# One score sum copied by ScalarE into another sum's bank, so that TensorE makes three products onto it

### What is the reference?

```python
output = x @ weight                       # V
q, k   = x @ wq, x @ wk
alpha  = maximum(q @ k.T, 0) * (adj != 0)
alpha  = softmax(alpha, axis=1 of (batch, n, m))    # over n
y      = x + alpha @ output
result = (y - mean(y)) / sqrt(var(y) + 1e-5)
```

### Which lines change?

ScalarE no longer stores P1 to SBUF: it copies it from sum1 into the bank of sum3, and TensorE makes P6, P7 and P4 onto that copy. So sum3 holds P1 + P6 after the third product; ScalarE stores this to SBUF (`store_e`), and P7 waits for that store. VectorE's two additions of P1 and GpSimd's one are gone. C21 is complete in the bank, and the lower tile's mask is made in two halves, the left one straight from the bank. In group 0, on ScalarE, the copy stands ahead of the store of V's fourth tile. The SBUF space that P1 took is free, so that the first four tiles of x are loaded after group 1's graph tiles and not after the last group.

```diff
                 block_product(sum2, T1, False, p5_done)
-                if i == 0:
-                    pe.wait_ge(q_stored, KT + 1)
-                elif i >= 2:
-                    pe.wait_ge(c21_done, i - 1)
-                block_product(sum3, T2, False, p6_done)
-                pe.wait_ge(p1_stored, i + 1)
+                pe.wait_ge(p1_copied, i + 1)
+                block_product(sum3, T2, True, p6_done)
                 block_product(sum1, R21, True, c11_done)
-                pe.wait_ge(p1_p6_done, i + 1)
+                pe.wait_ge(e_stored, i + 1)
                 block_product(sum3, T3, True, p67_done)
...
-            def store_p1(i):
+            def copy_p1(i):
                 if i == 0:
-                    act.wait_ge(xt_split, KT * NH)
-                    act.wait_ge(s_summed, 4 * KH)
-                elif i >= 2:
-                    act.wait_ge(c21_done, i - 1)
+                    act.wait_ge(q_stored, KT + 1)
+                    act.wait_ge(t_summed, t_count(T1, 0))
+                elif i == 1:
+                    act.wait_ge(b_split, 7 * KH)
+                else:
+                    act.wait_ge(c21_masked, i - 1)
                 act.wait_ge(p1_done, i + 1)
-                nc.scalar.copy(p1[i], group_ps[i][0]).then_inc(p1_stored, 1)
+                nc.scalar.copy(group_ps[i][2], group_ps[i][0]).then_inc(p1_copied, 1)
+
+            def store_e(i):
+                if i == 0:
+                    act.wait_ge(b_split, b_lo_order.index((T1, 1)) + 1)
+                    act.wait_ge(t_summed, t_count(T2, 1))
+                elif i == 1:
+                    act.wait_ge(b_split, 7 * KH)
+                act.wait_ge(p6_done, i + 1)
+                nc.scalar.copy(c_place(i, 0, 1), group_ps[i][2]).then_inc(e_stored, 1)
...
             split_b(T3, 1)
+            copy_p1(0)
             store_v(3)
-            store_p1(0)
             split_b(T4, 1)
             store_p5(0)
+            store_e(0)
             for i in range(1, PAIRS):
-                store_p1(i)
+                copy_p1(i)
                 store_p5(i)
+                store_e(i)
                 softmax(2 * i - 2)
                 softmax(2 * i - 1)
...
             form_t(T4, 1)
-            form_p1_p6(0)
             split_b(T4, 1)
             dve.wait_ge(b_split, 7 * KH)
             for i in range(PAIRS):
                 upper, lower = i, PAIRS + i
-                if i > 0:
-                    form_p1_p6(i)
...
-                form_c21(i)
+                dve.wait_ge(p674_done, i + 1)
+                dve.wait_ge(graph_loaded[1], DMA * (i + 1))
+                mask(lower, half(0), group_ps[i][2], c21_masked)
                 clip(2 * i, upper_masked)
...
-                dve.wait_ge(c21_done, i + 1)
-                dve.wait_ge(graph_loaded[1], DMA * (i + 1))
-                mask(lower, slice(0, N), probs[:, lower, :], lower_masked)
+                dve.wait_ge(c22_done, i + 1)
+                mask(lower, half(1), probs[:, lower, half(1)], lower_masked)
...
-                pool.wait_ge(p1_stored, i + 1)
-                pool.wait_ge(p5_stored, i + 1)
-                place = c_place(i, 1, 1)
-                nc.gpsimd.tensor_tensor(place, p1[i], place, ALU.add).then_inc(p1_p5_done, 1)
```

More of the change, by code:

```diff
@@ L87, in graph_attention_layernorm @@
         v_raw = sb("v_raw", [P, EARLY, D], F32)
-        p1 = [rows[:, i % 2, :] for i in range(PAIRS)]
         least = sb("least", [P, MT], F32)
@@ L149, in graph_attention_layernorm @@
         p674_done = sem("p674_done")
-        p1_stored = sem("p1_stored")
+        p1_copied = sem("p1_copied")
         p5_stored = sem("p5_stored")
-        p1_p5_done = sem("p1_p5_done")
-        p1_p6_done = sem("p1_p6_done")
+        e_stored = sem("e_stored")
         c11_masked = sem("c11_masked")
@@ L156, in graph_attention_layernorm @@
         c12_done = sem("c12_done")
-        c21_done = sem("c21_done")
+        c21_masked = sem("c21_masked")
         upper_masked = sem("upper_masked")
@@ L258, in _ @@
                     sp.dma_start(graph[:, slot, :], adj_t[tile(slot * PAIRS + i), :]).then_inc(graph_loaded[slot], DMA)
-            sp.wait_ge(c21_done, PAIRS)
-            for n in range(XS):
-                sp.dma_start(rows[:, n, :], x[tile(n), :]).then_inc(rows_loaded[n], DMA)
+                if i == 1:
+                    for n in range(XS):
+                        sp.dma_start(rows[:, n, :], x[tile(n), :]).then_inc(rows_loaded[n], DMA)
             for n in range(MT):
@@ L731, in split_b @@
                                         ALU.subtract).then_inc(b_split, 1)
[L733 to L737, removed]
             def form_c22(g):
                 dve.wait_ge(p67_done, g + 1)
-                dve.wait_ge(p1_p5_done, g + 1)
+                dve.wait_ge(p5_stored, g + 1)
                 place = c_place(g, 1, 1)
@@ L748, in form_c12 @@
                 dve.wait_ge(p53_done, g + 1)
-                dve.wait_ge(p1_p6_done, g + 1)
+                dve.wait_ge(e_stored, g + 1)
                 place = c_place(g, 0, 1)
                 nc.vector.tensor_tensor(place, group_ps[g][1], place, ALU.add).then_inc(c12_done, 1)
-            def form_c21(g):
-                dve.wait_ge(p674_done, g + 1)
-                nc.vector.tensor_tensor(c_place(g, 1, 0), group_ps[g][2], p1[g], ALU.add).then_inc(c21_done, 1)
             def split_v(m):
@@ L951, in _ @@
             pool.wait_ge(constants, 2)
-            for i in range(PAIRS):
-                pool.wait_ge(p1_stored, i + 1)
-                pool.wait_ge(p5_stored, i + 1)
-                place = c_place(i, 1, 1)
-                nc.gpsimd.tensor_tensor(place, p1[i], place, ALU.add).then_inc(p1_p5_done, 1)
             for n in range(MT - 1):
```

### What does the profiler show before the change?

One profiled execution on the slowest core, in us unless ns is written; L12 is line 12 of the kernel. 1 busy time (PEld: TensorE's weight loads), 2 busy tenths in 40 slices (PEclk: granted clock), 3 DMA queues, 4 the chain that ended last, 5 costly groups with the idle time before them and its releaser, 6 DMA issues.

```text
span 153.1 us, 2169 instructions; the slowest of 8 cores (150.1 to 153.1 us)
## 1 busy us (share of the span) xinstructions
PE 146.4 (96%) x652; PEld 121.3 (79%) x652; DVE 98.2 (64%) x160; ACT 60.5 (40%) x100; POOL 19.1 (12%) x42
## 2 busy tenths in 40 slices
PE   6999999999999999999999999999999999999960
PEld 6988888888888887888888888888888888888840
DVE  0475779999156996967779779864246347428432
ACT  3155765896235371251632536931302210212001
POOL 2000000000000003030300300000031431440721
PEclk9998888999999999999999999888899999999999
DMA  4899980052000000440624408300002232321021
GB/s 130 171 282 273 280 238 2 2 178 96 4 0 0 0 0 0 135 146 0 173 101 133 141 4 215 59 0 2 0 0 74 101 105 75 131 71 68 36 101 68
DMA packets 6587, 13.77 MB, mean 90 GB/s; under 512 B 688, under 2 KB 1200, under 8 KB 6576
## 3 DMA queue, kind: packets, MB, share of 16 engines
q1 hardware_dynamic: 6432, 13.50, 29.6%
q10 hardware_dynamic: 144, 0.13, 0.3%
HBM read 11.53 MB, written 2.10 MB: 89 GB/s over the span
## 4 chain that ended last, share of the span: by engine, by line
PE 96%; DVE 1%; issue 0%; ACT 0%; POOL 0%; DVEq 0%; ACTq 0%; POOLq 0%
PE ps L283 28%; PE ps L284 28%; PE ps L285 28%; PE ps L300 3%; PE ps L334 2%; PE ps L310 2%; PE ps L307 2%; PE ps L348 1%; PE ps L353 1%; PE ps L341 1%; DVE stats L803 0%; DVE xt_raw L929 0%; ACT xt_raw L651 0%; POOL filler_bits L943 0%; PE ps L463 0%
## 5 line engine op out<-in xcount | busy, mean ns | idle before, releaser
L284 PE MATMUL ps<-b_lo,b_hi 128*128 128x512 f32 x64 | 25.5, 398 | 0.0
L283 PE MATMUL ps<-b_hi 128*128 128x512 f32 x64 | 25.5, 398 | 0.0
L285 PE MATMUL ps<-b_hi,b_lo 128*128 128x512 f32 x64 | 25.5, 398 | 0.0
L769 DVE TENSOR_TENSOR b_lo<-probs,b_hi 128x1024 fp32r<-128x1024 f32 x8 | 9.8, 1225 | 16.1 <-ACT b_hi L557 16.1
L557 ACT CAST b_hi<-probs 128x1024 fp32r<-128x1024 f32 x8 | 8.4, 1051 | 22.6 <-PE ps L285 22.6
L958 POOL TENSOR_TENSOR probs<-xt_raw,probs 128x512 f32<-128x512 f32 x4 | 5.2, 1302 | 78.9 <-ACT probs L530 78.9
L283 PEld LDWEIGHTS ps<-b_hi 128*128 128x128 f32 x64 | 12.4, 194 | 2.6
L285 PEld LDWEIGHTS ps<-b_hi,b_lo 128*128 128x128 f32 x64 | 12.4, 194 | 2.6
L284 PEld LDWEIGHTS ps<-b_lo,b_hi 128*128 128x128 f32 x64 | 12.4, 194 | 2.6
L284 PE MATMUL ps<-xt_lo,a_hi 128*128 128x512 f32 x32 | 13.0, 407 | 0.0
L285 PE MATMUL ps<-xt_hi,a_lo 128*128 128x512 f32 x32 | 13.0, 407 | 0.0
(11 more groups left out here) (97 smaller groups left out, 259.9 us busy)
## 6 DMA issues: line engine op xcount, KB each, us to landing
xt_raw<-adj_t SPq DMA_DIRECT2D x8, 512.0 KB, 3.4
xt_raw<-x_t SPq DMA_DIRECT2D x8, 256.0 KB, 10.6
xt_raw<-x SPq DMA_DIRECT2D x8, 256.0 KB, 2.8
out<-xt_raw SPq DMA_DIRECT2D x8, 256.0 KB, 2.1
probs<-wk_t SPq DMA_DIRECT2D x4, 256.0 KB, 5.9
probs<-w SPq DMA_DIRECT2D x1, 1024.0 KB, 12.6
probs<-wq_t SPq DMA_DIRECT2D x2, 256.0 KB, 7.2
probs<-wq_t SPq DMA_DIRECT2D x3, 128.0 KB, 5.9
```

The source lines that it names most:

```text
L283: pe.matmul(dst, left[0], right[0], start=first, stop=False, skip_group_check=onto)
L284: pe.matmul(dst, left[0], right[1], start=False, stop=False, skip_group_check=onto)
L285: return pe.matmul(dst, left[1], right[0], start=False, stop=last, skip_group_check=onto)
L769: nc.vector.tensor_tensor(p_lo[:, n % 2, :, :], probs[:, :, tile(n)], p_hi[:, n % 2, :, :].bitcast(F32), ALU.subtract).then_inc(p_split, 1)
```

### How long did it take before?

| what | value |
|---|---|
| time, median of 3 runs | 153.11 us (152.97 to 153.88) |
| profiled execution's own time | 154.44 us |
| span of its slowest core | 153.1 us (the cores: 150.1 to 153.1) |
| TensorE matmul busy | 146.4 us, 96% of the span, 652 matmuls |
| VectorE busy | 98.2 us, 64% |
| ScalarE busy | 60.5 us, 40% |
| GpSimd busy | 19.1 us, 12% |
| mean granted TensorE clock | 0.962 on the slowest core, 0.986 at best |

### Did it help?

Change in run time: +1.1%.

The changed kernel takes 155.00 us (median of 4 runs, 154.85 to 155.36) against 153.22 us (median of 4, 152.97 to 153.88): a ratio of 1.0113, 95% interval 1.0076 to 1.0150. It is 1.78 us slower. The experiments ran later, on two chips; whether one of them is the chip of this timing isn't recorded.

What follows compares the result with a forecast made beforehand. The prediction took TensorE to bound the kernel and added only its new group 0 waits: 153.11 + 0.95 = 154.06 us. It forecast 154.0 us, with a range of 153.1 to 155.0.

Steps and rivals of the forecast that it cites:

- the pause: Group 0: TensorE's new waits before P6 and P7, put at 0.95 us in the sum.
- TensorE bounds the kernel: Where the change acts: TensorE waits only for the filler at the start, so relieved helpers and earlier x loads bring nothing.
- P6 would start 0.52 us late: Group 0: P6 waits for ScalarE's copy of P1, ending at 55.12, and starts near 55.49 in place of 54.97.
- P7 would start 1.0 us late in all: Group 0: P7 waits for the store of P1 + P6, starting at about 58.7 in place of 57.72, P6's delay included.
- ScalarE's two added operations find room from group 1 on: Groups from 1 on: ScalarE is idle when P5 ends, so both operations fit before P7; no delay.
- the sum of 154.06 us: Whole kernel: 153.11 + 0.95 = 154.06 us, 0.6% slower; 0.83 for within 1%.
- The term left at zero: Granted clock, 0.962 on the slowest core: no change in the sum; a little higher after the pause would leave 153.1 us.
- a fall of the clock after the pause: After group 0's waits: a falling clock would cost more than the pause itself, beyond the sum; no size or own chance.

### Why was the prediction right on the pause and short of the time?

The main cause of the measured loss that the runs show is two new waits of TensorE on ScalarE in group 0. They cost 0.9 us, half of the 1.78: the groups grew by 0.89 us on the die with full clock in the first timing, and the changed kernel lost 0.8 to 1.1 us where the clock held. It is shown both ways: with group 0 alone put back as it was, the loss went to nothing (ratio 0.9999, interval 0.9983 to 1.0014), and the two waits alone, put into the kernel before, cost 1.1 us (ratio 1.0073, 1.0048 to 1.0097). The other half was there only in the first timing.

- That TensorE bounds the kernel, so that work taken from VectorE and GpSimd and the earlier loads of x bring nothing: right. VectorE and GpSimd were relieved of 4.0 and 5.2 us, and the kernel with the change in the last three groups alone, and with the early loads, took the time of the kernel before to 0.1 us.
- That P6 would start 0.52 us late behind the copy of P1: right, it was 0.51. The slot of the copy, behind two casts, and the 0.37 from a release to the matmul (0.36 in the changed kernel) were both read from the timelines before.
- That P7 would start 1.0 us late in all, the second delay containing the first: right. In the kernel before P7 started 5.47 us behind the first matmul of group 0 (52.25 to 57.72, core 3), in the changed kernel 6.44 us behind it (53.01 to 59.45, core 5), 0.97 more. The store of P1 + P6 stood behind the last cast and the store of P5, as foreseen; with it ahead of the store of P5 the second wait vanished, and 0.39 us of loss were left.
- That ScalarE's two added operations find room from group 1 on: right, with no wait of TensorE there. The last three groups even took 28.63 us in place of 28.74 on core 3, so that the four grew by 0.89 us, a little less than the 0.95 that the sum took.
- That the sum of 154.06 us, and 154.0 with it, would be the likeliest time: this step failed. The time was 155.0, the very edge of the range, and over 1% slower, to which it gave 0.13; that the range still held it was luck, since nothing in the sum led there. The term left at zero was the granted clock. It is the likely place of the 0.9 us that the pause doesn't account for: in all four timed runs of the changed kernel the slowest core was one of cores 4 to 7, at a mean clock of 0.958 to 0.969, and on the later chips the means were 0.99 to 1.00 and the loss 0.8 to 1.1 us. But it is not shown how much of it came with the change. The prediction named a fall of the clock after the pause as a cost beyond its sum that would exceed the pause, with no price worked out. The one fall that came after the pause cost 0.85 us, not more than the pause, and another one came before it.

What stays open is what makes the clock fall, and why the changed kernel lost 0.9 us more than its pause in the first timing. In the profile from that timing one die (cores 4 to 7) fell to 0.81 twice while the other was at 1.00. From 38 to 42 us, ahead of the pause and of the early loads of x, this cost core 5 0.9 us; between 72 and 79 us it made the groups take 40.14 us where the other die took 39.29, 0.85 more. This 0.85 and the pause come near to 1.78, but that is no proof, since the kernel before lost time to the clock too. The fall is not a sure consequence of the change: run once more, with the clock near 1.00, the changed kernel took 151.73 and 152.07 us against 150.95, so 0.8 and 1.1 us of loss; with the loads of x put back the loss was 0.93 us, and with the pause alone 1.1 us, with no fall in the groups of any of their profiles. Nor is it foreign to the kernel before: in its profile cores 2 and 3 were at 0.81 from 98 to 112 us, which cost them 2.1 us, in a stage where the changed kernel was at 1.00. Whether the pause or the early loads bring the fall on where the clock is prone to it was not shown: it fell in no later profile, with them or without.

The fall in the groups, on core 4 of the changed kernel (start:end, length, busy time and number of operations of TensorE, its weight loads, VectorE, ScalarE and GpSimd; then clock, DMA share, GB/s):

```profile
70.00:72.00 2.00, 2.00 (x11) 1.63 (x10) 1.20 (x3) 0.30 (x2) 0.00 (x0) 1.00 0.92 206
72.00:74.00 2.00, 2.00 (x9) 1.65 (x8) 1.89 (x4) 0.00 (x0) 0.00 (x0) 0.85 0.32 118
74.00:76.00 2.00, 2.00 (x9) 1.67 (x8) 1.87 (x5) 0.57 (x1) 0.00 (x0) 0.81 0.83 260
76.00:78.00 2.00, 2.00 (x10) 1.64 (x9) 0.89 (x2) 0.90 (x2) 0.00 (x0) 0.81 0.70 233
78.00:80.00 2.00, 2.00 (x10) 1.67 (x9) 0.47 (x2) 2.00 (x4) 0.00 (x0) 0.96 0.08 31
```

TensorE was busy without a gap from 60 us on, before the fall, through it and after it: the level is 0.81 of the full 2.4 GHz, between the two levels 1.2 and 2.4, and matmuls then start 0.26 us apart in place of 0.23. The Trainium skill's page "TensorE: Matmul & The Clock Gate", section "Seeing it yourself", tells of a peak-current limit that takes a whole die to 13/16 of the full clock. The trace agrees in the level (0.81), and in this fall all four cores of one die show it; in the fall of the kernel before from 98 to 112 us only cores 2 and 3 of their die do. The same section of the Trainium skill has the limit hold while the load lasts. Here it ended near 79 us under the same load, and the measurement decides.

### What carries over to other kernels?

TensorE, saturated here, had no slack: relieving its helpers gave nothing, and its two new waits on one of them, which delayed matmuls by 0.51 and 0.35 us, cost 0.9 us. Before a product is made to depend on a copy, find the copy's slot in the helper's order at the tightest place, here the first group, where ScalarE still had casts to make; in the three later groups the same dependency was free. Time a loss of about 1% where the clock holds as well: this one was 1.78 us in a timing in which the clock fell, and 0.8 to 1.1 us where it held. And when a fall of the clock seems to explain a difference, look for falls in the profile of the other kernel, and in the stages that the change doesn't touch.

### What was not expected of the hardware?

The granted clock of one die fell to 0.81 for about 6 us in the middle of an unbroken run of matmuls, and a later profile of the same kernel showed no such fall (core means 0.993 to 1.000). In the first profile of the kernel before, two cores of a die fell to 0.81 from 98 to 112 us while the other two stayed at 1.00.

On core 5 of the changed kernel ScalarE's copy of 128x512 from bank to bank took 571 to 585 ns (median 572), and its stores of P5 and of P1 + P6 from a bank to SBUF 582 to 591 (median 588). The Trainium skill's page "ScalarE: Activation LUTs", section "Step-by-step: what each stage is for", says that PSUM is the lower-latency place for ScalarE to write to. The trace agrees, by some 16 ns in the medians.

The releaser that the profile names is an inference: for the first new wait it named VectorE's split, where the matmul started 0.36 us behind ScalarE's copy and where, without that copy, there was no wait.
